# Cross-attention and feed-forward kernel: Q and K stacks reloaded in one 128-row transfer, with padded groups in the DRAM scratch

## What was changed

The scratch of a stack gets 32 rows for each group instead of 24, so that it has the layout of the stack's 128 partitions, and the load of a stack is one transfer of 1 MB instead of four of 192 KB. It overwrites all partitions of a stack, those of the ones too; so the two rows of ones of K are written to the scratch, and the remaining spare rows (six of K, eight of Q for each group) get values of Wk as a fill. This is done once for each of the two halves of the scratch: for the first before all stacks, for the second behind the first load of Q. The ones come from a memset of four partitions; the memsets of the three whole K stacks are gone. The load of batch 1 now has to wait itself for what the last of these memsets waited for.

```diff
--- before.py
+++ after.py
@@ -195,7 +195,7 @@
 
     with ExitStack() as ctx:
         sem = lambda n: ctx.enter_context(nc.semaphore(n))
-        scr = nc.dram_tensor("stack_scratch", [2, 2, ROWGROUPS, PARTS, DK, GROUPS, M, S], F32, kind="Internal").ap()
+        scr = nc.dram_tensor("stack_scratch", [2, 2, ROWGROUPS, SLOT, GROUPS, M, S], F32, kind="Internal").ap()
         x2d = nc.dram_tensor("x2_scratch", [2, B, P, KB, S], F32, kind="Internal").ap()
         x1d = nc.dram_tensor("x1_scratch", [B, S, D], F32, kind="Internal").ap()
         PS = ctx.enter_context(nc.psum_tensor("PS", [P, 8, 512], F32))
@@ -309,7 +309,7 @@
         stack_in = [[sem(f"stack_in{w}{i}") for i in range(RING)] for w in range(2)]
         x1_written = sem("x1_written")
         nm_in = [sem(f"nm_in{i}") for i in range(2)]
-        ones_set = sem("ones_set")
+        ones_set, spare_written = sem("ones_set"), sem("spare_written")
 
         pool_setup, dve_setup, mixed, wo_low = [
             sem(n) for n in ("pool_setup", "dve_setup", "mixed", "wo_low")]
@@ -387,6 +387,21 @@
             sp.dma_start(Wn[3][:, :, :], columns(WoT)).then_inc(w_in[3], 16)
             sp.dma_start(bob[:, :], bo).then_inc(bo_in, 16)
 
+            def spare_rows(i):
+
+                sp.wait_ge(ones_set, 1)
+                sp.dma_start(scr[KW, i, :, RROWS:SROWS].rearrange("q s u m t -> q s (u m t)"),
+                             Kst[slot(2)][0:ROWGROUPS, :, :, :].rearrange("q u m t -> q (u m t)").bitcast(F32)
+                             .unsqueeze(1).broadcast_to([ROWGROUPS, SROWS - RROWS, H * S])).then_inc(spare_written, 16)
+                for w, r0 in ((KW, SROWS), (QW, RROWS)):
+                    n = (SLOT - r0) * H * S // 16
+                    sp.dma_start(scr[w, i, :, r0:SLOT].rearrange("q s u m t -> q (s u m t)")
+                                 .rearrange("q (x f) -> x q f", x=16),
+                                 Wk.rearrange("(q r) c -> q (r c)", q=ROWGROUPS)[:, 0:16 * n]
+                                 .rearrange("q (x f) -> x q f", x=16)).then_inc(spare_written, 16)
+
+            spare_rows(0)
+
             def load_weights(j):
                 mj = min(P, F - j * P)
 
@@ -417,26 +432,28 @@
                         sp.wait_ge(act_done, ACTED[j])
                         if b >= 2:
 
-                            sp.wait_ge(stack_in[w][(b - 2) % RING], 16 * ROWGROUPS * ((b - 2) // RING + 1))
+                            sp.wait_ge(stack_in[w][(b - 2) % RING], 16 * ((b - 2) // RING + 1))
+                        rows = scr[w, b % 2, :, 0:RROWS].rearrange("q (s d) u m t -> (d u m) s q t", s=PARTS)
                         for part, src in (((0, kqH), (2, kqH), (1, kqL)), ((0, kqH), (1, kqH), (2, kqL)))[w]:
                             if src is kqL:
                                 ended(sp, *j)
-                            sp.dma_start(scr[w, b % 2, :, part].rearrange("q d u m t -> (d u m) q t"),
-                                         src[w][:, :, :].bitcast(F32)).then_inc(stack_written[w], 16)
+                            sp.dma_start(rows[:, part], src[w][:, :, :].bitcast(F32)).then_inc(stack_written[w], 16)
                     if j[0] == "stack_load":
                         w = j[1]
                         r = b % RING
                         st = (Kst, Qst)[w][slot(b)]
                         sp.wait_ge(stack_written[w], 16 * PARTS * (b + 1))
-                        if b < RING:
-                            sp.wait_ge(ones_set, (1, 3, 2)[b])
-                        else:
-
+                        sp.wait_ge(spare_written, 16 * 3 * min(b + 1, 2))
+                        if b == 1:
+                            multiplied(sp, "bias_dot")
+                            sp.wait_ge(wo_low, 1)
+                        if b >= RING:
                             sp.wait_ge(b_ready, PAIRS * (b - RING + 1))
-                        for q in range(ROWGROUPS):
-                            sp.dma_start(st[SLOT * q:SLOT * q + RROWS, :, :, :].rearrange("p u m t -> p (u m t)").bitcast(F32),
-                                         scr[w, b % 2, q].rearrange("s d u m t -> (s d) (u m t)")
-                                         ).then_inc(stack_in[w][r], 16)
+                        sp.dma_start(st[:, :, :, :].rearrange("p u m t -> p (u m t)").bitcast(F32),
+                                     scr[w, b % 2].rearrange("q s u m t -> (q s) (u m t)")
+                                     ).then_inc(stack_in[w][r], 16)
+                        if (w, b) == (QW, 0):
+                            spare_rows(1)
                     if j[0] == "xres":
 
                         since(sp, x2n_ready, b)
@@ -492,8 +509,7 @@
             pool.affine_select(out=ident[:, :], in_=ident[:, :], compare_op=ALU.not_equal, fill=1.0, base=0,
                                pattern=[[-1, P]], channel_multiplier=1).then_inc(pool_setup, 1)
             pool.wait_ge(mixed, 3)
-            for k in (Kst[slot(0)], Kst[slot(2)]):
-                pool.memset(k[:, :, :, :].bitcast(F32), 1.0).then_inc(ones_set, 1)
+            pool.memset(Kst[slot(2)][0:ROWGROUPS, :, :, :].bitcast(F32), 1.0).then_inc(ones_set, 1)
 
             def power(b):
                 pool.wait_ge(stat, 3 * b + 3)
@@ -515,10 +531,6 @@
                             for i in range(PER):
 
                                 pool.memset(v[:, i:H:PER, :, DK * PER + i], 1.0).then_inc(pool_setup, 1)
-                    if j[0] == "bias_out":
-                        ended(pool, "bias_out")
-                        pool.wait_ge(wo_low, 1)
-                        pool.memset(Kst[slot(1)][:, :, :, :].bitcast(F32), 1.0).then_inc(ones_set, 1)
                     if j[0] == "shift":
                         u = j[2]
                         q = GROUPS * j[1] + u
@@ -914,7 +926,7 @@
                     b, i = divmod(g, PAIRS)
                     if i == 0:
                         for w in range(2):
-                            pe.wait_ge(stack_in[w][b % RING], 16 * ROWGROUPS * (b // RING + 1))
+                            pe.wait_ge(stack_in[w][b % RING], 16 * (b // RING + 1))
                     for bank in range(2 if g == 0 else 0):
                         ended(pe, *LATEST[bank])
                     since(pe, max_ready, 2 * g)
```

## The program it belongs to

```python
# x, ctx: (8, 128, 512) float32; H = 16 heads, M = 4, dk = 8
def xattn(q, k, v, ...):
    def proj(x, W, bias):                       # (b, H, s, dk, M)
        return (x @ W.T + bias).reshape(b, s, H, dk, M).transpose(0, 2, 1, 3, 4)
    def interfere(x):
        return x + 0.1 * amp[0] * einsum('bhsdi,hij->bhsdj', x, interference)
    qh, kh, vh = (interfere(proj(...)) for q, k, v)
    scores = einsum('bhqdm,bhkdm->bhqkm', qh, kh) / sqrt(dk)
    weights = softmax(scores, axis=3)           # over the keys
    out = einsum('bhqkm,bhkdm->bhqdm', weights, vh)
    return out.transpose(0, 2, 1, 3, 4).reshape(b, s, dm) @ Wo.T + bo

x = x + xattn(layernorm(x), ctx, ctx, ...)
n = layernorm(x)
x = x + (silu(n @ W_gate.T) * (n @ W_up.T)) @ W_down.T
```

## The kernel as it stood

| | |
|---|---|
| time, median of 3 runs | 444.7 us (441.26 to 448.11) |
| profiled execution: time / span | 446.75 us / 444.9 us |
| TensorE matmul busy | 414.2 us, 93% |
| VectorE busy | 265.8 us, 60% |
| ScalarE busy | 170.9 us, 38% |
| GpSimd busy | 56.0 us, 13% |
| mean granted TensorE clock | 0.977 of full speed |
| DMA traffic | 60.20 MB, 64026 packets, mean 135 GB/s |
| stack loads | 64 issues of 192 KB, 32 each for K and Q |
| scratch writes of K and Q | 48 issues of 256 KB |

### Profiler output for the unedited kernel

One profiled execution on the slowest core, in us unless ns is written; L12 is line 12 of the kernel. 1 busy time (PEld: TensorE's weight loads), 2 busy tenths in 40 slices (PEclk: granted clock), 3 DMA queues, 4 the chain that ended last, 5 costly groups with the idle time before them and its releaser, 6 DMA issues. The chain is left out here.

```text
span 444.9 us, 9185 instructions
## 1 busy us (share of the span) xinstructions
PE 414.2 (93%) x3614; PEld 323.6 (73%) x3614; DVE 265.8 (60%) x516; ACT 170.9 (38%) x374; POOL 56.0 (13%) x98
## 2 busy tenths in 40 slices
PE   8778699989999999998699999999999999999997
PEld 8665576767677767775466777778887888888875
DVE  4655847878888889877579757674432224312312
ACT  4333215655555546554365564253221111111110
POOL 4300312222123122211212100000000000000000
PEclk9999959999999999999979999999999999999999
DMA  8885585776777777689825124477120003200002
GB/s 217 281 204 127 160 184 140 166 191 147 185 213 192 193 188 193 158 251 269 213 83 162 59 85 123 143 238 232 33 96 0 0 2 117 73 0 0 1 0 94
DMA packets 64026, 60.20 MB, mean 135 GB/s; under 512 B 7440, under 2 KB 50448, under 8 KB 62448
## 3 DMA queue, kind: packets, MB, share of 16 engines
q1 hardware_dynamic: 61360, 59.07, 48.9%
q0 software_dynamic: 2048, 0.54, 0.6%
q10 hardware_dynamic: 576, 0.01, 0.1%
HBM read 38.09 MB, written 20.97 MB: 133 GB/s over the span
## 5 line engine op out<-in xcount | busy, mean ns | idle before, releaser
L570 ACT ACTIVATE PT<-PS 128x512 f32<-128x512 f32 x128 | 69.5, 595 | 81.1 <-PE PS L943 81.0
L739 DVE TENSOR_REDUCE mx<-PS 128x4 f32<-128x512 f32 x128 | 82.2, 684 | 25.2 <-PE PS L934 24.9
L934 PEld LDWEIGHTS PS<-Kst,Qst 24*128 24x128 f32 x512 | 35.1, 193 | 33.8 <-issue 29.9
L527 POOL DMA_DIRECT2D Qst<-nmT x64 | 36.9, 580 | 161.3 <-ACT nmT L536 161.1
L934 PE MATMUL PS<-Kst,Qst 24*128 24x128 f32 x512 | 44.1, 292 | 9.4 <-issue 7.4
L716 DVE SCALAR_TENSOR_TENSOR cin<-xin,PS 128x512 f32<-128x512 f32 (+1 forms) x22 | 15.1, 688 | 59.4 <-ACT xin L556 59.3
L943 PE MATMUL PS<-Qst,Kst 26*128 26x128 f32 x512 | 43.8, 290 | 0.0
L966 PE MATMUL PS<-PT,Vpad 128*32 128x128 f32 x1024 | 38.6, 281 | 0.4 <-ACT reg L577 0.4
L556 ACT ACTIVATE xin<-PS 128x512 f32<-128x512 f32 (+1 forms) x22 | 13.2, 598 | 66.4 <-PE PS L869 64.3
L869 PE MATMUL PS<-x2H,gH 128*128 128x512 f32 (+1 forms) x88 | 35.5, 404 | 1.1 <-DVE kq L724 1.1
L943 PEld LDWEIGHTS PS<-Qst,Kst 26*128 26x128 f32 x512 | 34.6, 191 | 1.8 <-issue 1.8
(11 more groups left out here) (126 smaller groups left out, 792.4 us busy)
## 6 DMA issues: line engine op xcount, KB each, us to landing
stack_scratch<-kqH SPq DMA_DIRECT2D x32, 256.0 KB, 2.9
Kst<-stack_scratch SPq DMA_DIRECT2D x32, 192.0 KB
Qst<-stack_scratch SPq DMA_DIRECT2D x32, 192.0 KB
stack_scratch<-kqL SPq DMA_DIRECT2D x16, 256.0 KB, 3.4
fin<-in_WgT_dram SPq DMA_DIRECT2D x10, 256.0 KB, 3.1
fin<-in_WuT_dram SPq DMA_DIRECT2D x10, 256.0 KB, 4.0
fin<-in_WdT_dram SPq DMA_DIRECT2D x10, 256.0 KB, 4.6
xin<-in_x_dram SPq DMA_DIRECT2D x8, 256.0 KB, 6.5
```

What stands on the lines that cost most here:

```text
L527: pool.dma_start(Qst[slot(j[1])][RROWS + p:P:SLOT, u, :, :].bitcast(F32), nmT[q % 2][4 * M * p:4 * M * (p + 1), :].bitcast(F32)).then_inc( ...
L570: act.activation(PT[e % PTN][:, k, :, :], PS[:, 2 + k, :].rearrange("p (c t) -> p c t", c=4), ACT.Exp, scale=DK ** -0.5).then_inc(exp_read ...
L739: dve.tensor_reduce(mx[:, 2 * i + k, :], PS[:, k, :].rearrange("p (m t) -> p m t", m=M), AX.X, ALU.max, negate=True).then_inc(max_ready, 1)
L934: last = pe.matmul(PS[:, h, m * S:m * S + S], Q[SLOT * q:SLOT * q + RROWS, u, m, :], K[SLOT * q:SLOT * q + RROWS, u, m, :], start=True, st ...
```

## Expected

TensorE, busy 93% of the span, was taken as the bound; start and batch 1 gains nearly cancelled crowded-stretch costs, with a slight rise from traffic, giving 445 us, range 437 to 454.

## On the chip

Faster: a run takes 1.5% less time than it did.

| | before | after |
|---|---|---|
| time, median of 20 runs each | 445.88 us (441.26 to 450.01) | 437.79 us (435.70 to 441.84) |
| profiled execution: time / span | 446.75 / 444.9 us | 441.73 / 439.9 us |
| granted clock of that execution | 0.977 | 0.972 |
| DMA traffic | 60.20 MB | 65.44 MB |

The ratio is 0.9848, 95% interval 0.9824 to 0.9872: the kernel became 1.5% faster, 8.1 us between the medians. The profiled execution of the changed kernel is one of its longer ones; another ran at 437.0 us with a clock of 0.988. So the two traces differ by 5.0 us of span, less than the medians do. One disturbed execution in each of the last two experiments (2068.45 and 996.31 us) is left out of their medians.

What follows compares the result with a forecast made beforehand.

Steps and rivals of the forecast that it cites:

- the costs that the forecast added up: Crowded stretches: 256 KB more per stack delays small transfers, +1 to +4 us over two or three exposed places.
- Per engine that is 64 KB for a stack either way: the larger load should take about as long.: Stack loads: 24 rows on 12 engines or 128 on 16 both give 64 KB per engine, so about equal time.
- The count of engines: First stack loads, 34 to 38 us: DMA share 0.76 read as 24 rows, two on each of 12 engines.
- The crowded stretches: From 211 to 221 us and similar places: small maxima transfers wait behind 256 KB more per stack, +1 to +4 us.
- The start: First K and Q loads: issuing one load instead of four ends at best 1.1 us earlier; sum 0 to -1 us.
- The fill of the scratch: Before the first stack: 512 KB pass in about 2 us; queues stand idle from 20 to 23 us.
- Batch 1: Normalization of xin behind the 1.80 us memset of K ones: without the memset perhaps 0.3 us returns.
- The clock: After batch 1's waits the granted clock is 0.50; if it held without the memset, about 6 us more gained.

Runs made afterwards that it cites:

- the last two experiments: Changed kernel with loads in four neighbouring 32-row blocks, except spread rows in the first batch alone (441.96 us, 0.9956) or the last alone (442.03 us, 0.9903).

## Review

### Why the kernel became faster, though no change was forecast

The forecast was 445 us, no change with a slight rise, in a range of 437 to 454 us. The measured 437.79 us lies at the edge of that range, and the gain of 8.1 us between the medians (ratio 0.9848, 0.9824 to 0.9872) is one that the forecast did not have. That the time is inside the range at all is owed to its width: the costs that the forecast added up pointed to a rise.

**The main cause is the rate at which a stack is written into SBUF.** A load of 24 or 32 neighbouring partitions is slow, one that reaches over all 128 is not: an 8 KB row took 616 ns in blocks of 24, 608 ns in blocks of 32, and 309 ns in the one transfer (medians of the packets). From 34 to 38 us, while the first stacks load, blocks of 24 rows moved 166 GB/s, blocks of 32 rows 219 GB/s, and the one transfer of 128 rows 375 GB/s (with a part of the fill of the scratch in it). With the load cut back into four blocks of 32 neighbouring rows the kernel took 443.16 us; with the same four transfers on rows four apart it took 439.16 us, moved 335 GB/s and needed 309 ns for a row. With the scratch read in blocks and only the SBUF partitions spread a row took 309 ns too (341 GB/s from 34 to 37 us), and the ratio to the kernel before was 0.985, that of the change. So neither the number of transfers nor the reading of DRAM is the cause.

The Trainium skill (SBUF — State Buffer, Door 1: The DMA port swizzle) says that four neighbouring partitions share a port, that partitions 32 apart share it too, and that a port asymptotically takes 27.2 GB/s. By that rule 24 neighbouring rows reach 6 of 16 ports and 32 reach 8. The runs agree: 166 / 6 = 27.7 and 219 / 8 = 27.4 GB/s for each port.

**The step that failed: "Per engine that is 64 KB for a stack either way: the larger load should take about as long."** The forecast took the DMA engines for the limit of a load and divided its bytes among them. The count of engines was read rightly: the DMA share of 0.76 is what 12 of 16 busy engines give (0.75). The Trainium skill (DMA: Bandwidth & Descriptors, Why a DMA increments its semaphore by 16 and not by 1) says that a transfer takes the largest number of engines up to 16 that divides its rows on both sides, so 12 for 24 rows, and the trace agrees. What was missed is that these engines were themselves held up: 166 GB/s over 12 engines is 13.8 GB/s each, while the profile before had 387 GB/s at a share near 1.0 from 15 to 17 us, when 128-row weight loads ran, which is 24 GB/s each. The second half of that stretch, in the kernel before:

```profile
16.00:17.00 1.00, 1.00 (x11) 1.00 (x10) 0.80 (x2) 0.70 (x2) 0.00 (x0) 1.00 1.04 387
```

Bytes per engine, divided by one rate for all shapes, was the wrong sum. Busy engines were taken for the limit, and they were waiting on the side they wrote to. An estimate from these rates: at 24 GB/s an engine's 64 KB take 2.7 us, at 13.8 GB/s 4.7 us, so 2 us less in each of 16 loads, with a third more bytes. In the traces, the first K and Q loads took 12.7 us from the first issue to the last landing in the kernel before, 12.8 us with blocks of 32 rows, and 9.1 us with the one transfer.

**The crowded stretches went the other way than forecast, by the same step.** The forecast added 1 to 4 us because each stack brings 256 KB more, and the small transfers of the row maxima wait behind it. Instead SyncE's queue took 46.0% of the DMA engines' time for 64.31 MB, down from 48.9% for 59.07 MB. The transfers of the maxima landed in 2.4 us instead of 3.4 us in the median and in 5.9 instead of 8.7 us at worst. In the kernel before, those issued from 211.85 us on took up to 8.7 us, so the last landed at 221.1 us, and TensorE, idle for 3.72 us, went on at 221.16 us; the trace names no releaser, but the K load in flight landed only behind that, at 221.3 us. In the changed kernel the same group, issued from 211.55 us, landed after 5.3 us at most, and TensorE did not wait for it. Its longest wait there, 1.44 us, is for the group before, issued from 206.59 us; here the trace names the releaser itself ("DMA Qst<-nmT"). It is the late transfers that count, and not the median: with the rows spread the median was 3.0 us and the kernel as fast, while the worst was 5.8 to 6.0 us in every fast form, against 8.0 us with blocks of 32 rows.

**The start.** Forecast 0 to -1 us, from issuing one load instead of four. The wait of 1.50 us before the first scores is gone; with blocks of 32 rows it was 1.62 us, and with the spread rows, in four issues, nil. So it was the rate of the loads and not their issue, the same step again. (The first scores were no earlier in the trace, 40.43 against 40.28 us: the K load was issued at 29.22 instead of 27.53 us, in an execution whose granted clock had fallen to 0.50 at 16 us.) The fill of the scratch did cost nothing, as forecast, since it ran in a gap of the queues and they were nearly idle again from 21 us.

**Batch 1.** Forecast about 0.3 us from the memset that is gone. It was right in kind: the wait for the normalized x went from 2.11 to 1.62 us, and back to 2.11 us with the memsets put back. With them the kernel took 437.98 us, so this is not where the gain comes from. The clock did not hold either: the changed kernel also ran at a granted clock of 0.50 (1.2 GHz) from 55 to 66 us, after waits of 1.62 and 0.87 us.

**The sum.** The two traces differ by 5.0 us of span. TensorE's idle time (span less matmul busy time) fell by 6.4 us, from 30.7 to 24.3 us, and its busy time rose by 1.4 us, in an execution with a granted clock of 0.972 instead of 0.977. Of the idle time, 6.0 us stood ahead of the first-pass scores: 9.4 us before, 3.4 us after, 8.9 us with blocks of 32 rows, 2.4 us with spread rows. Three waits of the kernel before make up most of it, and none of the three is left: 1.50 us for the first stacks, and 1.17 us (at 91.60 us) and 3.72 us, which both ended as transfers of maxima landed (at 91.5 and 221.1 us). The second of them, in the trace of the kernel before:

```profile
91.60 0.33 PE L934 MATMUL PS<-Kst,Qst 24*128 24x128 f32 x2 [1.17 <-issue]
```

The other 3.1 us of the 8.1 us between the medians are not in the traces: the changed kernel's profiled execution was 3.9 us longer than its median, the other one 0.9 us. The mean granted clock does not explain the gain: its median was 0.982 over the 20 executions of the changed kernel, and 0.981 to 0.984 over those of the kernel before in the experiments. Which batches' loads pay was not settled: fast loads in the first batch alone gave a ratio of 0.9956, in the last alone 0.9903, against 0.9947 (0.9914 to 0.9980) for none.

**Two parts of the gain.** From blocks of 24 to blocks of 32 rows, 0.5%: this holds the padding, 16 engines instead of 12, a third more bytes and the memsets that are gone, all together. From there to rows over all of SBUF, 0.9 to 1.2% (443.16 against 437.79 to 439.16 us).

### What to carry to other kernels

Before a DMA is costed by bytes per engine, work out GB/s per busy engine in the stretch and compare it with a stretch of full-height loads: 13.8 against 24 GB/s for each busy engine says that the engines wait on something. Bytes that let a load cover all 128 partitions can be cheaper than none, here 5.24 MB more in less engine time; and where one transfer isn't possible, rows spread over the height of SBUF do nearly as well. A large part of the gain shows in the small transfers behind the big ones, so look at the longest of their times to landing, not only at that of the loads.

### What the runs showed of the hardware that was not expected

A DMA share of 1.05 with 219 GB/s: packets held up at the place they write to count as busy, so a full share does not mean a full rate. The same four transfers of 256 KB, written to partitions four apart instead of neighbouring ones, ran at 335 GB/s (34 to 38 us), and an 8 KB packet of them took 309 ns instead of 608 ns.
